# Joining the token stage into the mixing loop, with square masks and another way out for the value product

## The diff under test

The two runs of `token_phase` and `hidden_phase` go; their work on one group becomes short steps in `mix_phase`'s loop, at fixed lags behind the group (13 to 25 steps), through the same banks pM and pG. The mask is put into each bank by four 32x32 matmuls, each on rows and columns of its own, from a table with the row blocks rotated. The value product is copied out of pO by ScalarE and multiplied by the padding mask by GpSimd; its gate product comes one step later.

```diff
-def mix_phase(nc, sem, wts, xn, fx):
+def mix_phase(nc, sem, wts, xn, tok, dram):
...
-    LAG = 7
+    LAG = 22
     SCALE = float(np.sqrt(DH))
-    LINKS = 18
+    LINKS, FL = 13, 4
+    TP = 4
+    GATE = NE * WG
+    X1, X2, X3, X4 = 1, 2, 3, 4
+    XL, ZL = 6, 5
...
+        PIECES = {(0, "a"): KX, (0, "b"): KSX, (0, "d"): KK, (1, "a"): KQ, (1, "d"): KQ + 1, (2, "a"): KQ + 2, (2, "d"): KQ + 3, (3, "d"): KV}
+        TOKEN = {(13, "b"): X1, (14, "b"): X2, (15, "a"): X3, (23, "b"): X4}
...
+                if has(2):
+                    j = it * 8 + r
+                    g2, gp2, b2 = earlier(it, r, 2)
+                    pool.wait_ge(s_msk, g2 + 1)
+                    pool.wait_ge(s_omr, j - 1)
+                    ge(pool, s_gl, j - 2)
+                    mark(pool, s_poolmark)
+                    pool.tensor_tensor(om[:, :, :], omr[:, :, :], mskT[gp2][:, b2 * P:(b2 + 1) * P].unsqueeze(1).broadcast_to((P, NE, P)),
+                                       ALU.mult).then_inc(s_om, 1)
+                late = group_at(it, r, has, 20)
+                if late:
+                    affine(*late)
+                late = group_at(it, r, has, 8)
                 if late:
                     mixture(*late)
+                late = group_at(it, r, has, 25)
+                if late:
+                    gated(*late)
...
+            def mask(table, n):
+
+                if n % 2 == 0:
+                    mark(pe, s_pemark)
+                for c in range(NH):
+                    r = (c + n) % NH
+                    rows, cols = slice(r * HP, (r + 1) * HP), slice(c * HP, (c + 1) * HP)
+                    pe.matmul(pS[cols, n, :], eye[rows, rows], table[rows, n, :, :].rearrange("p e t -> p (e t)"), start=True, stop=False)
 
...
+            def token(h, hp, k):
+
+                if k == X1:
+                    pe.wait_ge(s_f, (h + 1) * FL)
+                if k == X3:
+                    pe.wait_ge(s_tx, h * XL + 1)
+                if k == X4:
+                    pe.wait_ge(s_hx, (h + 1) * 2)
+                mark(pe, s_pemark)
+                if k == X1:
+                    for b in range(GB):
+                        m = pe.transpose(pM[0:D, b * P:(b + 1) * P], f[hp][:, b, :], ident[:, :])
+                elif k == X2:
+                    m = pe.matmul(pM[0:D, :], fc1[:, :], fT[:, :], start=True, stop=True)
+                elif k == X3:
+                    for b in range(GB):
+                        m = pe.matmul(pM[:, b * D:(b + 1) * D], hT[:, b * P:(b + 1) * P], fc2[:, :], start=True, stop=True)
+                else:
+                    for b in range(GB):
+                        m = pe.transpose(pM[0:D, b * P:(b + 1) * P], hx[hp][:, b, :], ident[:, :])
+                m.then_inc(s_tp, 1)
+
...
-                    pe.matmul(pS[:, n, :], ident4[:, 0, :], causal4[:, :, :].rearrange("p e t -> p (e t)"), start=True, stop=False)
+                    mask(causal, n)
...
-                    pe.matmul(pS[:, n, :], causal4[:, 0, :], ident4[:, :, :].rearrange("p e s -> p (e s)"), start=True, stop=False)
+                    mask(causalT, n)
...
                 if has(0):
                     scores(it, r)
+                through_pM(it, r, has, "a")
                 if has(2):
                     g2, gp2, b2 = earlier(it, r, 2)
                     if b2 == 0:
                         pe.wait_ge(s_qev, g2 * QP + QP)
                     pe.wait_ge(s_exp, 2 * j - 2)
-                    ge(pe, s_om, j - 2)
+                    ge(pe, s_omr, j - 2)
                     for n in range(NH):
                         m = pe.matmul(pO[n * HP:(n + 1) * HP, :], v1[gp2][:, b2, n * HP:(n + 1) * HP], exT[:, n, :], start=True, stop=True)
                     m.then_inc(s_pv, 1)
-                if has(0) and piece_at(it, r, 0) is not None:
-                    piece(g + 1, piece_at(it, r, 0), 1 - gp)
+                at = group_at(it, r, has, 24)
+                if at:
+                    pe.wait_ge(s_tev, count_of(at[0], X4))
+                    pe.wait_ge(s_raw, bound(j - 3, B))
+                    for b in range(GB):
+                        m = pe.matmul(pG[:, GATE + b * NH:GATE + (b + 1) * NH], hxT[:, b * P:(b + 1) * P], fgate[:, :], start=True, stop=True)
+                    m.then_inc(s_tg, 1)
+                if has(3):
+                    pe.wait_ge(s_om, j - 2)
+                    ge(pe, s_raw, j - 3)
+                    if group_at(it, r, has, 25):
+                        pe.wait_ge(s_gr, group_at(it, r, has, 25)[0] + 1)
+                    for e in range(NE):
+                        m = pe.matmul(pG[:, e * WG:(e + 1) * WG], om[:, e, :], selg[:, e, :], start=True, stop=True)
+                    m.then_inc(s_gl, 1)
+                through_pM(it, r, has, "b")
                 if has(1):
                     scores_T(it, r)
                 if has(0):
@@ -1524,14 +1671,7 @@
                     for e in range(NE):
                         m = pe.transpose(pT[:, e, :], mx[:, e, :], ident[:, :])
                     m.then_inc(s_t, 1)
-                if has(2):
-                    pe.wait_ge(s_om, j - 1)
-                    ge(pe, s_raw, j - 2)
-                    for e in range(NE):
-                        m = pe.matmul(pG[:, e * WG:(e + 1) * WG], om[:, e, :], selg[:, e, :], start=True, stop=True)
-                    m.then_inc(s_gl, 1)
-                if has(0) and piece_at(it, r, 1) is not None:
-                    piece(g + 1, piece_at(it, r, 1), 1 - gp)
+                through_pM(it, r, has, "d")
...
+                through_pM(it, r, has, "a")
+                if has(2):
+                    act.wait_ge(s_pv, j - 1)
+                    ge(act, s_om, j - 2)
+                    act.activation(omr[:, :, :].rearrange("p e s -> p (e s)"), pO[:, :], ACT.Copy).then_inc(s_omr, 1)
...
-            dve.tensor_copy(ident4[:, :, :], ident[:, :].unsqueeze(1).broadcast_to(blocks)).then_inc(s_prep, 1)
-            dve.tensor_copy(causal4[:, :, :], causal[:, :].unsqueeze(1).broadcast_to(blocks)).then_inc(s_prep, 1)
+            dve.tensor_copy(eye[:, :], ident[:, :]).then_inc(s_prep, 1)
+            for k, table in enumerate((causal, causalT)):
+                dve.tensor_copy(table[:, :, :, :], masks[:, k * NH:(k + 1) * NH, :].unsqueeze(2).broadcast_to((P, NH, NE, P))).then_inc(s_prep, 1)
...
+            def hidden_mean(h, hp):
+                chain(s_tx, h * XL + 4, dve.tensor_reduce(hmean[:, :], hv[hp], AX.X, ALU.add))
+                chain(s_tx, h * XL + 5, dve.scalar_tensor_tensor(hv[hp], over(hmean, DH), -1.0 / DH, hv[hp], ALU.mult, ALU.add))
...
-                if has(2):
-                    g2, gp2, b2 = earlier(it, r, 2)
-                    dve.wait_ge(s_pv, j - 1)
-                    dve.tensor_tensor(om[:, :, :], pO[:, :].rearrange("p (e s) -> p e s", e=NE),
-                                      mskT[gp2][:, b2 * P:(b2 + 1) * P].unsqueeze(1).broadcast_to(blocks), ALU.mult).then_inc(s_om, 1)
-                on(10, scaled)
-                on(6, logits)
-                on(7, gates)
-                on(9, spread_of)
+                on(8, gates)
+                on(17, hidden_mean)
+                on(10, spread_of)
+                on(18, hidden_spread)
+                on(7, logits_top)
                 if has(0):
                     dve.wait_ge(s_t, j + 1)
                     dve.tensor_tensor(qA[:, :, :], qT[gp][:, :, cols], pT[:, :, :], ALU.add).then_inc(s_qa, 1)
-                on(8, centred)
-                if has(0) and r % GB == 1 and piece_at(it, r, 0) is not None:
+                on(16, second)
+                on(25, gate_share)
+                on(9, centred)
+                on(6, logits)
+                on(14, shown)
+                on(11, scaled)
+                on(19, hidden_scaled)
+                on(24, gate_logits)
+                if has(0) and r % GB == 1 and piece_at(it, r, "a") is not None:
                     zeros(it * 2 + r // GB + 1, 1 - gp)
...
-def token_phase(nc, sem, name, wts, src, out, two, dram=None):
...
-def hidden_phase(nc, sem, wts, hx):
...
+        xn = ph.enter_context(nc.sbuf_tensor("f_xn", [P, B, D], F32))
         norm_phase(nc, sem, "n2", tok, xn)
-        mix_phase(nc, sem, wts, xn, xn)
...
-    out["causal"] = np.triu(np.full((P, P), -1e30, f32), 1)
+    causal = np.triu(np.full((P, P), -1e30, f32), 1)
+    out["masks"] = np.stack([np.roll(m, n * 32, axis=0) for m in (causal, causal.T) for n in range(4)], axis=1)
...
-    out["fc2b"] = np.tile(ffn["fc2_b"], NH)
+    out["fc2"] = np.concatenate([out["fc2"], np.tile(ffn["fc2_b"], NH)[None, :]], axis=0)
```

More of the change, by code:

```diff
@@ L1348, in bank @@
             return ph.enter_context(nc.psum_tensor("mx_" + name, shape, F32))
-        ident, causal, hlw, hlbc, hlb = (wts[n] for n in ("ident", "causal", "hlw", "hlb_col", "hlb"))
+        ident, masks, hlw, hlbc, hlb = (wts[n] for n in ("ident", "masks", "hlw", "hlb_col", "hlb"))
         wqk, wv, selg, gateb = (wts[n] for n in ("ffq", "ffv", "selg", "gateb"))
```

(192 more changed lines are left out.)

217 lines of the change are left out of this document (14 added, 203 removed).

## The computation

```python
sx = jnp.einsum('bsh,ndh->bnsd', x, hl_w) + hl_b[None, :, None, :]
pad = sx == 0
q = jnp.einsum('bnsd,neod->bneso', sx, wq); k = ...; v = ...
causal = jnp.where(jnp.tril(jnp.ones((s, s), bool)), 0.0, -jnp.inf)
att = jax.nn.softmax(jnp.einsum('bnesd,bntd->bnest', q, k) * d ** 0.5 + causal, axis=-1)
qkv = jnp.einsum('bnest,bntd->bnesd', att, v)
qkv = jnp.where(pad[:, :, None], 0.0, qkv)
gs = ...                       # softmax of a gate over the experts
mixed = ...                    # sum over experts of qkv * gs
fx = layernorm(mixed + resid, ln_g, ln_b) ...
pm = fx == 0
hx = jax.nn.relu(jnp.where(pm, 0.0, fx @ fc1_w.T + fc1_b))
hx = jnp.where(pm, 0.0, hx @ fc2_w.T + fc2_b)
fout = layernorm(hx + fx, fnorm_g, fnorm_b) ...
fg = jax.nn.softmax(fout @ fgate_w.T, axis=-1)
out = h + fout * fg
```

## The kernel as it stood

| | |
|---|---|
| median of 3 runs | 2339.93 us |
| profiled execution, its own time | 2339.29 us |
| its span in the profile | 2337.5 us |
| TensorE matmul busy | 2091.6 us (89%) |
| TensorE weight load busy | 1378.9 us (59%) |
| VectorE / ScalarE / GpSimd busy | 1249.3 / 1058.9 / 586.3 us |
| mean granted TensorE clock | 0.914 |

### One profiled run, no edit

One profiled execution on the slowest core, in us unless ns is written; L12 is line 12 of the kernel. 1 busy time (PEld: TensorE's weight loads), 2 busy tenths in 40 slices (PEclk: granted clock), 3 DMA queues, 4 the chain that ended last, 5 costly groups with the idle time before them and its releaser, 6 DMA issues. The chain is left out here.

```text
span 2337.5 us, 44968 instructions
## 1 busy us (share of the span) xinstructions
PE 2091.6 (89%) x16531; PEld 1378.9 (59%) x16595; DVE 1249.3 (53%) x2063; ACT 1058.9 (45%) x2463; POOL 586.3 (25%) x1260
## 2 busy tenths in 40 slices
PE   4999999999999699997499999966999999998667
PEld 2777777777777478876345555542444444444336
DVE  4666666666666355543523333343566566566575
ACT  1565556556566333332234444432455455544222
POOL 1434343434343100007313333320010111111101
PEclk8999999999999799997669999986999999999555
DMA  2000000000000000000000000000000000000001
GB/s 75 19 10 11 18 10 9 10 19 9 10 0 1 14 12 0 0 0 1 0 1 2 0 0 0 0 2 1 1 1 1 0 0 0 0 0 1 0 0 36
DMA packets 17058, 16.18 MB, mean 7 GB/s; under 512 B 11696, under 2 KB 13680, under 8 KB 16944
## 3 DMA queue, kind: packets, MB, share of 16 engines
q1 hardware_dynamic: 16944, 14.77, 2.1%
HBM read 12.66 MB, written 2.10 MB: 6 GB/s over the span
## 5 line engine op out<-in xcount | busy, mean ns | idle before, releaser
L461 PE MATMUL pc<-cv_h,cv_ws 128*128 128x512 f32 x2112 | 557.8, 410 | 10.3 <-POOL cv_h L337 10.2
L461 PEld LDWEIGHTS pc<-cv_h,cv_ws 128*128 128x128 f32 x2112 | 387.6, 192 | 109.9 <-POOL cv_h L334 9.6
L1672 DVE TENSOR_REDUCE mx_mx<-mx_pS 128x8 f32<-128x1024 f32 x128 | 150.9, 1221 | 159.1 <-PE mx_pS L1487 159.1
L638 DVE SCALAR_TENSOR_TENSOR cv_h<-pa,cv_h 128x512 fp32r<-128x512 f32 x256 | 164.6, 683 | 39.9 <-ACT cv_h L526 39.9
L805 PE MATMUL ml_p<-ml_z1s,ml_w2s 128*128 128x512 f32 x768 | 180.2, 394 | 0.0
L1571 ACT ACTIVATE mx_exT<-mx_pS 128x1024 f32<-128x1024 f32 x128 | 124.1, 1021 | 95.8 <-PE mx_pS L1502 95.8
L805 PEld LDWEIGHTS ml_p<-ml_z1s,ml_w2s 128*128 128x128 f32 x768 | 144.2, 189 | 29.9
L526 ACT ACTIVATE cv_h<-pa 128x512 fp32r<-128x512 f32 x256 | 138.0, 589 | 49.2 <-PE pa L415 32.5
L540 ACT ACTIVATE tok<-pt 128x128 f32<-128x128 f32 x448 | 118.0, 281 | 80.7 <-PE pt L427 80.7
L1415 POOL TENSOR_TENSOR mx_prod<-mx_raw,mx_wg 128x1024 f32<-128x1024 f32 x16 | 31.0, 1937 | 472.3 <-DVE mx_wg L1635 472.3
L320 POOL CAST cv_h<-cv_h 128x508 fp32r<-128x508 f32 x64 | 39.0, 609 | 414.8 <-DVE cv_h L638 414.8
(11 more groups left out here) (275 smaller groups left out, 4050.0 us busy)
## 6 DMA issues: line engine op xcount, KB each, us to landing
cv_xw<-x SPq DMA_DIRECT2D x16, 512.0 KB, 3.3
out<-tok SPq DMA_DIRECT2D x16, 128.0 KB, 2.0
weights<-mlp_w SPq DMA_DIRECT2D x1, 1024.0 KB, 7.5
feat<-w SPq DMA_DIRECT2D x1, 512.0 KB, 5.8
feat<-w SPq DMA_DIRECT2D x2, 256.0 KB, 6.5
weights<-ffq SPq DMA_DIRECT2D x1, 320.0 KB, 3.5
weights<-mlp_w SPq DMA_DIRECT2D x1, 256.0 KB, 5.2
weights<-selg SPq DMA_DIRECT2D x1, 168.0 KB, 3.3
```

What stands on the lines that cost most here:

```text
L461: m = pe.matmul(pc[:, b, :], ws[:, a, first_tap[kind] + k, :], src[k][:, c], start=(at == 0), stop=(at == total - 1))
L638: dve.scalar_tensor_tensor(phases0(buf, LO, q), windows0(q), 0.0, phases0(buf, HI, q).bitcast(F32), ALU.max, ALU.subtract).then_inc(s_a0fr ...
L1672: dve.tensor_reduce(mx[:, :, :].rearrange("p e (n c) -> p n e c", c=HP)[:, ns, :, DH], pS[:, ns, :].rearrange("p n (e t) -> p n e t", e=NE ...
```

## A guess before measuring

The prediction took TensorE at full clock as the loop's limit. It summed 2337 - 160 (stages) + 30 (drain) + 5 (start) - 8 (loop) to about 2204 us, and stated 2202 us, between 2165 and 2238.

## On the chip

Change in run time: -3.0%.

The changed kernel took 2270.66 us (median of 4 runs, 2266.83 to 2274.05) against 2340.13 us for the kernel before in the same comparison: a ratio of 0.970, 95% interval 0.968 to 0.972. It is faster by about 69 us; 138 us had been forecast. The profiled execution took 2270.59 us, its span is 2268.7 us.

The account below looks back on a forecast made before the run.

Parts of the forecast that it names:

- 160 us removed: Behind the mixing loop: the token stages, from about 2178 us to 2337.5 us, go as stages, saving 160 us.
- 30 us more drain: Behind the loop: the last group's chain of some thirty dependent small operations adds about 30 us beyond today's drain.
- 5 us of start: At the kernel's start: larger mask tables cost about 5 us.
- 8 us less loop: Mixing loop: within 0.5 us a step of before, likeliest about 8 us shorter over 64 steps.
- The token work in the loop costs about 0.9 us a step: Mixing loop: added transposes and products cost at most some 4.3 us per four-step group, about 0.9 us a step after overlap.
- Sixteen square masks take 0.5 us, so a step gives back about 1 us: Loop masks, twice a step: sixteen square matmuls at 0.5 us replace four at 1.03 us, saving about 1 us a step.
- The later gate product gives slack, so nothing is counted for it: Mixing loop: the later gate product gives the copy and GpSimd a step of slack; counted as nothing.
- Slower, if the square matmuls do not overlap at all: Loop masks: each sixteen costs four times 1.03 us, 6 us more a step, about 2590 us; chance of slower 0.06.

## Looking back

### Why the direction was right and the size wrong

The main cause of the measured gain is the join: three stages that ran one after another behind the loop, about 153 us at a granted clock of 0.50, became steps of the loop. With the join alone (full masks, the value product masked by VectorE) the kernel took 2295.1 us against 2343.2 us before on the same chip: what remained behind the last scores shrank from 188.2 us to 75.1 us, and the loop grew from 533.4 us to 599.3 us. The square masks give another 26 us or so: with full masks put back alone the kernel took 2296.2 us instead of 2270.7 us. The new way out of the value product gives nothing measurable: with it undone alone the kernel took 2267.9 us.

The forecast was a sum: 160 us removed, 30 us more drain (what runs on behind the last scores), 5 us of start, 8 us less loop; together 2204 us by that sum, 2202 us as stated. It missed by 69 us, and three of its terms failed: the gate product that moved was priced at nothing and cost about 22 us, the square masks were priced at 1 us a step and gave 0.63 us, 24 us less in all, and the drain was 19 us longer. No one of them is the whole miss: with the gate product put back the kernel still took 2242.5 us. Point by point:

- *The token work in the loop costs about 0.9 us a step.* Right in size: groups of four steps without it take 32.93 us, groups with all of it 36.92 us, 1.0 us a step, without the steps at a lower clock.
- *Sixteen square masks take 0.5 us, so a step gives back about 1 us.* The first half held (0.43 or 0.44 us where TensorE does not wait), the second did not: a group without token work takes 35.46 us with full masks and 32.93 us with square ones, 0.63 us a step. Here the shorter masks shortened the step only as far as the next wait, and both sets of masks write banks that another engine has yet to read: ScalarE for the exponentials ahead of the scores, VectorE for the maxima ahead of the transposed scores. The missing 0.37 us a step is 24 us on 64 steps.
- *The later gate product gives slack, so nothing is counted for it.* This step failed. On TensorE the product, about 1 us, moved from behind the transposed scores to ahead of them. It had been part of the work that covered the exponentials; now TensorE idles 0.36 us a step in front of the second half of the masks. With only the gate products put back behind the transposed scores the kernel took 2242.5 us, 28 us less, and in the profiled executions the loop took 546.7 us instead of 568.8 us; 5.7 us of the rest lie ahead of the first scores, where the work is the same, so the order itself is worth about 22 us. In the groups without token work it is 0.32 us a step (31.64 us a group against 32.93 us), on 64 steps 21 us.
- *The loop stays about 8 us shorter.* It became 35.4 us longer, 43 us from the forecast. The two points above are 45 us together. By the lengths of the steps, that the first groups carry no token work and the next ones only a part of it takes about 14 us off again; five steps at a lower clock (means of 0.84 to 0.88) add about 5 us, and one step with a wait of 3.6 us that the profile puts down to no engine about 3 us. That is 39 of the 43 us; the rest is not taken apart.
- *About 30 us of drain beyond today's.* Mis-sized. The forecast took 2178 us for the end of the loop's work; up to there the kernel before needed 28.7 us from its last scores, the changed one needs 77.9 us to its end, so 49 us more. Some 6 us of the 19 us above the forecast are that mark: the loop's last VectorE operation of the kernel before ran until 2183.3 us and the token stage's first product began at 2184.40 us, so the stages that went took 153 us and not 160 us.

```profile
start us, us, engine line op out<-in xcount [idle before <-releaser]
...
2182.87 0.43 DVE L1656 TENSOR_TENSOR f_xn<-mx_fg,weights 128x256 f32<-128x256 f32 x1
...
2184.40 1.89 PE L1765 MATMUL fc_pX<-weights,fc_xs 128*64 128x128 f32 x8 [19.48 <-POOL fc_xs L1751]
```

For the rest, the forecast priced one group's chain, and the trace of the changed kernel shows the last three groups going through their token steps one after another, each engine in the order of its program: the first token transposes of these groups start at 2211.90, 2224.46 and 2240.34 us, 13 and 16 us apart, in TensorE's timeline. That this order is what makes the drain long is argued from the trace; a shorter lag was not tried.

```profile
start us, us, engine line op out<-in xcount [idle before <-releaser]
...
2211.90 0.60 PE L1584 MATMUL mx_pM<-weights,mx_f 128*64 128x128 f32 x4
...
2224.46 1.06 PE L1584 MATMUL mx_pM<-weights,mx_f 128*64 128x128 f32 x4
...
2240.34 1.06 PE L1584 MATMUL mx_pM<-weights,mx_f 128*64 128x128 f32 x4
```

- *Larger mask tables at the start cost about 5 us.* The first scores came 6.1 us later, but this is not shown to be the tables: in four variants of the changed kernel, with the same tables, they came between 1615.1 and 1621.9 us, against 1615.9 us before.
- *Slower, if the square matmuls do not overlap at all.* They overlap: sixteen of them take 0.44 us, where a single one is listed with 0.39 us.

With the measured stretches the sum closes: 2204 us, plus 43 us for the loop, 19 us for the drain and 1 us for the start, is 2267 us; the span is 2268.7 us.

### What to carry to other kernels

When work is moved along an in-order engine, ask what it covered where it stood: here 1 us of TensorE work a step ran while ScalarE took the exponentials; with that work moved ahead of the transposed scores TensorE waited for them, at a cost of about 22 us in the loop. A shorter instruction in front of a bank that another engine still reads is worth its saving only up to that reader's end, so price it against the next wait. Work that is folded into a software-pipelined loop leaves its last lags behind the loop; count them for all groups that are still in flight, in program order, and at the clock that the rows show there (0.50 from 2220 us on, here).

### What the runs showed of the hardware

VectorE operations with two inputs in SBUF became much longer beside GpSimd. In the drain of the changed kernel (timeline) the first of two operations of the same shape took 0.42 us and the second, which began while a GpSimd product of 2.07 us ran, 2.04 us; it ended 0.3 us after that product.

```profile
start us, us, engine line op out<-in xcount [idle before <-releaser]
...
2225.38 0.42 DVE L1856 SCALAR_TENSOR_TENSOR mx_hid<-mx_f,mx_hid 128x256 f32<-128x256 f32 x1
2225.52 2.07 POOL L1469 TENSOR_TENSOR mx_prod<-mx_raw,mx_wg 128x1024 f32<-128x1024 f32 x1 [2.31 <-DVE mx_wg L1822]
2225.84 2.04 DVE L1857 TENSOR_TENSOR mx_hid<-mx_hid,mx_f 128x256 f32<-128x256 f32 x1
```

In the loop, from 1700 to 2100 us, the second of the two averaged 1.23 us, and 0.87 us with the value product back on VectorE, yet the kernel's time did not move measurably (2270.7 us and 2267.9 us): VectorE had room for it, with 63.5 us busy of the 100 us from 2000 to 2100 us. The Trainium skill, page "SBUF — State Buffer", section "Who interferes with whom", says that a VectorE instruction with two SBUF inputs contends with a GpSimd instruction that reads SBUF; these rows agree.

TensorE's clock fell inside the loop for short stretches, although TensorE was listed as busy throughout (busy time by stretch, changed kernel):

```profile
core 0: us, PE busy (x) PEld busy (x) DVE busy (x) ACT busy (x) POOL busy (x), PEclk, DMA share, GB/s
1900.00:1904.50 4.50, 4.50 (x46) 2.60 (x44) 3.17 (x6) 1.71 (x4) 0.89 (x1) 1.00 0.00 0
1904.50:1908.00 3.50, 3.50 (x29) 1.67 (x29) 0.00 (x0) 1.66 (x3) 3.32 (x4) 0.52 0.00 0
1908.00:1912.00 4.00, 4.00 (x57) 1.80 (x59) 3.57 (x6) 2.04 (x5) 2.92 (x4) 1.00 0.00 0
```

A mean of 0.52 of full speed is almost all at the lower of its two levels, 1.2 GHz, and made this step 10.8 us long where the same step of other groups took 9.7 us. In front of the fall stood, one after another, the token stage's gate product with 4 columns a matmul, the gate product with 84, and a product with 512 (1.1 us each). Steps of the same work kept the full clock elsewhere, and what decides between them stays open.
